# A decoder layer on eight cores: GpSimd adds the epsilons to two variances itself, and two of its steps wait for the normalised context keys

## The chip, the cores and the metric

The kernel runs on all 8 cores of one Trainium2 chip. Its time is that of the slowest core, in device microseconds. TensorE is PE in the profile, VectorE is DVE, ScalarE is ACT, GpSimd is POOL, and SyncE, which starts the loads here, is SP.

## The reference

A decoder layer of three parts works on four sequences of 256 tokens with 256 features: an attention with a gated state over 16 heads, then an attention part, then a feed-forward net with ternary weights. Each is followed by a layer norm without weights. The change is in the second part:

```python
q  = _ln(linear(ln_out, wq),  qln_w, qln_b)      # 16 heads of 128
qx = _ln(linear(ln_out, wqx), qxln_w, qxln_b)
k  = _ln(linear(ln_out, wk),  kln_w, kln_b)      # 8 groups of 128, two query heads each
v  = linear(ln_out, wv)
core = gqa(q, k, v)                              # over the 256 tokens of the sequence
kx, vx = split(cond @ w_kv_x.T)                  # cond: 1601 context rows of 256
kx = _ln(kx, kxln_w, kxln_b)
xout = gqa(qx, kx, vx)                           # over the 1601 context rows
out = fp8(concat(core, xout)) @ wproj
```

`_ln(x)` is (x - mean) / sqrt(var + EPS), with EPS = 1e-5. So there are two normalisations in the group loop that this change touches: that of queries and self keys (6 rows of 128 for each token), and that of the 1601 context keys.

## The kernel before

A core takes one half of a sequence's tokens (128) and the whole context of that sequence. The second part (`attention_two`) runs in raw form: each engine has a program of its own, written out in order, and the engines meet at semaphores. It loops over 8 groups `g` of heads. In the turn of group `g` the attention of `g` is computed and the inputs of group `f = g + 1` are projected and normalised. In the turns 1 to 6 (`project`) the context keys and values of `f` are projected within the turn too, in four pieces `m` of up to four tiles of 128 rows. Those of groups 0 and 1 are made ahead of the loop.

Products in float32 are made from pairs of rounded numbers: a high part, which ACT copies out, and a low part, which is the difference. For the weights of the next group but one GpSimd makes the low parts (`low_group`, L720): part `own` holds the 6 heads of queries, keys and values (128 x 1536), part `ctx` the 2 of context keys and values (128 x 512). For PSUM results and for the queries DVE makes the low parts.

The steps of one turn that the change touches are these:

- Variance of queries and keys. DVE takes the statistics from `qk_raw` (L1170, L1174), adds EPS in place (L1177), and raises `qk_eps`. GpSimd then takes the power -1/2 (`qk_roots`, L873), subtracts the mean (L874), and later scales the rows (`qk_normed`, L879), after which PE turns them (L1405).
- Variance of context keys. ACT drains each piece from PSUM (L957 to L959), DVE sums its squares (L1145), and after the second and fourth piece scales the sum and adds EPS (`x_variance`, L1139), and raises `x_eps`. GpSimd takes the power (`x_roots`, L884). DVE multiplies the raw keys by it (`x_normed`, L1155: 128x1024 for the first half, 128x512 and 65x128 for the second), PE turns them (L1414), ACT copies the high part (L1004), DVE makes the low part (`x_split`, L1161).
- Queries after turning (`qk_split`). DVE makes the low part of the keys (L1182), copies `q_full` to the high part (L1183) and subtracts that for the low part (L1185). PE's first scores of the next turn wait for L1185.
- Output of the self attention. ACT scales it into `y_self`, DVE rounds it to fp8 in three steps (L662, L664, L666), GpSimd finishes (L672, L674). On DVE the three steps stand right behind L1177.

GpSimd's order in a turn `g` with `project` is: scale the self probabilities (L918, L920), low part of the output weights (L888), scale the weights of `f + 1` (L693), low part `own` (L720), fp8 finish (L672, L674), `qk_roots`, `x_roots` for the first half, `qk_normed`, `x_roots` for the second half, low part `ctx` (L720). In the turn of group 6 there is no weight left to split; `hadamard` (L894 to L901) follows instead.

## Time and profile before

| what | value |
|---|---|
| time, median of 3 runs | 466.1 us (465.87 to 467.62) |
| profiled execution: span of its slowest core (core 2) | 463.6 us |
| spans of all cores in it | 458.3 to 463.6 us |
| mean granted TensorE clock, core 2 | 0.931 of full speed |
| PE busy | 386.3 us (83%) |
| DVE busy | 349.2 us (75%) |
| ACT busy | 253.1 us (55%) |
| POOL busy | 233.7 us (50%) |

The profile gives the profiled execution's span, not a device time around it; the span is 2.5 us under the median of the timed runs, and sums below are made on the span and then moved by that 2.5 us. Busy shares are means over the whole span. The second part runs from about 140 to 435 us; a turn of its loop takes 32.9 us (the same GpSimd instruction starts at 247.44 and 280.38 us). A wait is read from the idle time before an instruction and the releaser named with it. A stall inside an instruction is not idle time: it shows as a long duration of an instruction that is short elsewhere.

### The profile page before, as it was taken

The numbers are of one execution on the slowest core, as the hardware profiler recorded it, in microseconds if no ns is written. First come the engines' busy times: TensorE is split into PE (matmuls) and PEld (weight loads), VectorE is DVE, ScalarE is ACT, GpSimd is POOL, SyncE is SP. The second block draws the span as 40 slices with busy tenths as digits, with TensorE's granted clock in tenths as the row PEclk, the third lists the DMA queues.
The fourth block names the chain that finished last, engine by engine and source line by source line (L and its number), as shares of the span: only waits on it lengthen the run. The fifth ranks groups of instructions, "written<-read, shape, count | busy, mean of one in ns | idle before, by whom it ended". The sixth has DMA issues, their size and how long they took to land. (4 is left out here: it accounts for less than half of the span.)

```text
span 463.6 us, 7202 instructions; the slowest of 8 cores (458.3 to 463.6 us)
## 1 busy us (share of the span) xinstructions
PE 386.3 (83%) x2708; PEld 352.0 (76%) x2708; DVE 349.2 (75%) x666; ACT 253.1 (55%) x451; POOL 233.7 (50%) x229
## 2 busy tenths in 40 slices
PE   2997989859778388869989989789989989987582
PEld 2996878858777387759889889789889889977441
DVE  2367769697557977796998998798998998786644
ACT  3437263602514436665857677467777766765132
POOL 1527658241832366684745836645827823661220
PEclk9999999979779779898999999899999999998875
DMA  8622523010004310200501403201051111001000
GB/s 222 231 94 72 189 107 136 2 47 0 1 0 115 129 78 0 92 2 0 228 1 46 182 1 115 114 1 47 1 182 47 40 76 47 1 1 45 1 0 11
DMA packets 7377, 31.35 MB, mean 68 GB/s; under 512 B 2096, under 2 KB 2224, under 8 KB 5040
## 3 DMA queue, kind: packets, MB, share of 16 engines
q1 hardware_dynamic: 7344, 30.91, 19.1%
q8 instruction: 21, 0.34, 0.3%
q14 instruction: 12, 0.10, 0.1%
HBM read 30.77 MB, written 0.13 MB: 67 GB/s over the span
## 5 line engine op out<-in xcount | busy, mean ns | idle before, releaser
L135 PE MATMUL b_slot<-wb_hi,ctx_features_hi 128*128 128x256 f32 (+1 forms) x208 | 60.8, 292 | 5.2 <-DVE pT_lo L1220 4.1
L136 PE MATMUL b_slot<-wb_lo,ctx_features_hi 128*128 128x256 f32 (+1 forms) x208 | 59.5, 286 | 0.0
L137 PE MATMUL b_slot<-wb_hi,ctx_features_lo 128*128 128x256 f32 (+1 forms) x208 | 58.9, 283 | 0.0
L720 POOL TENSOR_TENSOR wb_lo<-wb_raw,wb_hi 128x1536 fp32r<-128x1536 f32 (+1 forms) x16 | 38.6, 2417 | 13.4 <-ACT wb_hi L714 13.4
L135 PEld LDWEIGHTS b_slot<-wb_hi,ctx_features_hi 128*128 128x128 f32 (+1 forms) x208 | 39.3, 189 | 6.4 <-DVE pT_lo L1220 5.1
L1016 ACT ACTIVATE probs_cross<-b_slot,mxx 128x1024 f32<-128x1024 f32 (+1 forms) x32 | 29.4, 925 | 19.8 <-DVE mxx L1202 19.8
L1198 DVE TENSOR_REDUCE mxp<-b_slot 128x1 f32<-128x1024 f32 (+1 forms) x32 | 30.9, 986 | 12.0 <-PE b_slot L137 12.0
L137 PEld LDWEIGHTS b_slot<-wb_hi,ctx_features_lo 128*128 128x128 f32 (+1 forms) x208 | 39.3, 189 | 0.0
L136 PEld LDWEIGHTS b_slot<-wb_lo,ctx_features_hi 128*128 128x128 f32 (+1 forms) x208 | 39.2, 188 | 0.0
L884 POOL TENSOR_TENSOR rx<-ssq,neg_half 128x8 f32<-128x8 f32 (+1 forms) x16 | 23.4, 1462 | 31.1 <-DVE ssq L1139 31.1
L1220 DVE TENSOR_TENSOR pT_lo<-b_slot,pT_hi 128x1024 fp32r<-128x1024 f32 (+1 forms) x32 | 32.5, 1018 | 7.6 <-ACT pT_hi L1031 7.0
L957 ACT ACTIVATE kx_sq<-b_slot 128x512 f32<-128x512 f32 (+1 forms) x32 | 16.5, 516 | 38.9 <-PE b_slot L137 38.9
L1031 ACT ACTIVATE pT_hi<-b_slot 128x1024 fp32r<-128x1024 f32 (+1 forms) x32 | 27.0, 866 | 14.4 <-PE b_slot L1462 14.4
L135 PE MATMUL b_slot<-pT_hi,vx_hi 128*128 128x256 f32 (+1 forms) x104 | 30.6, 294 | 3.4 <-DVE pT_lo L1220 2.5
L1462 PE MATMUL b_slot<-ident,probs_cross 128*128 128x128 f32 (+1 forms) x208 | 29.5, 291 | 2.1 <-DVE kx_lo L1161 1.2
L135 PE MATMUL b_slot<-kx_hi,qk_hi 128*128 128x512 f32 x64 | 24.0, 374 | 6.2 <-DVE qk_lo L1185 6.0
L136 PE MATMUL b_slot<-pT_lo,vx_hi 128*128 128x256 f32 (+1 forms) x104 | 29.1, 280 | 0.0
L137 PE MATMUL b_slot<-pT_hi,vx_lo 128*128 128x256 f32 (+1 forms) x104 | 29.1, 279 | 0.0
L1155 DVE TENSOR_TENSOR kx_raw<-kx_raw,rx 128x1024 f32<-128x1024 f32 (+2 forms) x24 | 27.9, 1190 | 1.2 <-POOL rx L884 1.1
L1462 PEld LDWEIGHTS b_slot<-ident,probs_cross 128*128 128x128 f32 (+1 forms) x208 | 25.4, 150 | 4.2 <-DVE kx_lo L1161 1.5
L693 POOL TENSOR_SCALAR wb_raw<-wb_raw,head_scale 128x256 f32<-128x256 f32 (+1 forms) x64 | 28.0, 457 | 0.0
L268 POOL TENSOR_TENSOR w_vg_lo<-vg_raw,w_vg_hi 128x2048 fp32r<-128x2048 f32 x4 | 18.2, 4541 | 17.0 <-ACT w_vg_hi L311 17.0
(319 smaller groups left out, 1346.1 us busy)
## 6 DMA issues: line engine op xcount, KB each, us to landing
wb_raw<-dram_w_group SPq DMA_DIRECT2D x8, 1024.0 KB, 8.5
vg_raw<-dram_abc_vg SPq DMA_DIRECT2D x4, 1024.0 KB, 6.7
wp_raw<-dram_w_proj SPq DMA_DIRECT2D x8, 512.0 KB, 3.9
sqk_raw<-dram_abc_sqk SPq DMA_DIRECT2D x3, 768.0 KB, 6.2
wo_raw<-dram_abc_wo SPq DMA_DIRECT2D x4, 512.0 KB, 4.6
ff_raw<-dram_w_gate SPq DMA_DIRECT2D x2, 1024.0 KB, 5.8
ff_raw<-dram_w_up SPq DMA_DIRECT2D x2, 1024.0 KB, 6.4
ff_raw<-dram_w_down SPq DMA_DIRECT2D x2, 1024.0 KB, 6.0
```

What stands on the lines that cost most here:

```text
L135: pe.matmul(out, lh, rh, start=first, stop=False, **kw)
L136: pe.matmul(out, lh, rl, start=False, stop=False, **kw)
L137: return pe.matmul(out, ll, rh, start=False, stop=last, **kw)
L693: last = pool.tensor_scalar(heads, heads, wb["head_scale"][:, kd, j:j + 1], 1.0, ALU.mult, ALU.mult)
L720: pool.tensor_tensor(wb["w"][1][:, :, heads], wb["raw"][g % 2][:, :, heads], wb["w"][0][:, :, heads].bitcast(F32), ALU.subtract).then_inc( ...
L884: pool.tensor_tensor(rx[:, t0:t1], ssq[:, t0:t1], neg_half[:, 0:t1 - t0], ALU.pow).then_inc(s["x_rms"], 1)
L1016: sl.release(act.activation(probs_x[:, n, k0:k1], flat(at("C", g, n, i))[:, 0:k1 - k0], ACT.Exp, bias=mxx[:, n:n + 1], accum_out=smp[:, n, ...
L1031: act.activation(pT[m % 2][0][0:r, 0:n].rearrange("p t n -> p (t n)"), flat(at("T", g, m))[0:r, 0:n * 2 * P], ACT.Copy).then_inc(s["pT_hi" ...
L1155: last = dve.tensor_tensor(kx_raw[0:r, a:a + n], kx_raw[0:r, a:a + n], rx[0:r, a:a + n].unsqueeze(2).broadcast_to([r, n, P]), ALU.mult)
L1198: dve.tensor_reduce(mxp[:, n, i:i + 1], flat(at("C", g, n, i))[:, 0:k1 - k0], AX.X, ALU.max).then_inc(s["max_part"], 1)
L1220: sl.release(dve.tensor_tensor(lo, flat(at("T", g, m))[0:r, 0:n * 2 * P], hi.bitcast(F32), ALU.subtract), "T", g, m)
L1462: last = pe.transpose(ps[0:r, (i * HPG + n) * P:(i * HPG + n + 1) * P], probs_x[:, n, t * P:t * P + r], ident[:])
```

## The change

The two additions of EPS leave DVE and are made by GpSimd, ahead of its powers; the sum for queries and keys goes to a new small tile `qk_var` in place of `qk_mv`. GpSimd has two new waits on `x_normed`, the semaphore that DVE raises after each half of the context keys has been multiplied by its root: one ahead of `qk_normed` (for the first half), one behind `x_roots` for the second half, and so ahead of the low part `ctx` (turns 1 to 5) or of `hadamard` (turn 6).

```diff
+        qk_var = sb("qk_var", [P, 6])
...
             def qk_roots(f):
+                pool.wait_ge(s["qk_stat"], 2 * f + 2)
+                pool.tensor_scalar(qk_var[:], qk_mv[:, :, 1], 1.0, EPS, ALU.mult, ALU.add).then_inc(s["qk_eps"], 1)
                 pool.wait_ge(s["qk_eps"], f + 1)
-                pool.tensor_tensor(qk_rstd[:], qk_mv[:, :, 1], neg_half[:, 0:6], ALU.pow).then_inc(s["qk_rms"], 1)
+                pool.tensor_tensor(qk_rstd[:], qk_var[:], neg_half[:, 0:6], ALU.pow).then_inc(s["qk_rms"], 1)
...
             def x_roots(f, i):
                 t0, t1 = ((0, HALF_TILES), (HALF_TILES, CT))[i]
+                pool.wait_ge(s["x_summed"], UNITS * f + 2 * i + 2)
+                pool.tensor_scalar(ssq[:, t0:t1], ssq[:, t0:t1], 1.0 / P, EPS, ALU.mult, ALU.add).then_inc(s["x_eps"], 1)
                 pool.wait_ge(s["x_eps"], 2 * f + i + 1)
...
                 if project:
                     qk_roots(f)
                     x_roots(f, 0)
+                    pool.wait_ge(s["x_normed"], 2 * f + 1)
                     qk_normed(f)
                     x_roots(f, 1)
+                    pool.wait_ge(s["x_normed"], 2 * f + 2)
...
         def _(dve):
-            def x_variance(f, i):
-                t0, t1 = ((0, HALF_TILES), (HALF_TILES, CT))[i]
-                dve.wait_ge(s["x_summed"], UNITS * f + 2 * i + 2)
-                dve.tensor_scalar(ssq[:, t0:t1], ssq[:, t0:t1], 1.0 / P, EPS, ALU.mult, ALU.add).then_inc(s["x_eps"], 1)
...
             def x_stats(f, m):
...
-                if m % 2:
-                    x_variance(f, m // 2)
...
             def inputs_stats(f):
...
-                dve.wait_ge(s["qk_stat"], 2 * f + 2)
-                dve.tensor_scalar(qk_mv[:, :, 1], qk_mv[:, :, 1], EPS, None, ALU.add).then_inc(s["qk_eps"], 1)
```

GpSimd in the turn of group 1, kernel before, from the low part `own` to the low part `ctx` (in brackets the semaphores waited for; `b_` marks those of this part, `w_` those of the weights):

```order
L720 TENSOR_TENSOR wb_lo<-wb_raw,wb_hi 128x2x768 [waits w_hi_own]
L672 TENSOR_TENSOR wide_self<-y_self,e_self 128x256 [waits b_rounded_s]
L674 TENSOR_TENSOR cat_self<-wide_self,e_self 128x256 [waits b_rounded_s]
L873 TENSOR_TENSOR qk_rstd<-qk_mv,neg_half 128x6 [waits b_qk_eps]
L874 TENSOR_TENSOR qk_raw<-qk_raw,qk_mv 128x768
L884 TENSOR_TENSOR rx<-ssq,neg_half 128x8 [waits b_x_eps]
L879 TENSOR_TENSOR qk_raw<-qk_raw,qk_rstd 128x768 [waits b_qk_centred,b_qk_rms]
L884 TENSOR_TENSOR rx<-ssq,neg_half 128x5 [waits b_x_eps]
L720 TENSOR_TENSOR wb_lo<-wb_raw,wb_hi 128x2x256 [waits w_hi_ctx]
```

GpSimd in the same place, kernel after:

```order
L720 TENSOR_TENSOR wb_lo<-wb_raw,wb_hi 128x2x768 [waits w_hi_own]
L672 TENSOR_TENSOR wide_self<-y_self,e_self 128x256 [waits b_rounded_s]
L674 TENSOR_TENSOR cat_self<-wide_self,e_self 128x256 [waits b_rounded_s]
L874 TENSOR_SCALAR qk_var<-qk_mv 128x6 [waits b_qk_stat]
L876 TENSOR_TENSOR qk_rstd<-qk_var,neg_half 128x6 [waits b_qk_eps]
L877 TENSOR_TENSOR qk_raw<-qk_raw,qk_mv 128x768
L887 TENSOR_SCALAR ssq<-ssq 128x8 [waits b_x_summed]
L889 TENSOR_TENSOR rx<-ssq,neg_half 128x8 [waits b_x_eps]
L882 TENSOR_TENSOR qk_raw<-qk_raw,qk_rstd 128x768 [waits b_qk_centred,b_qk_rms,b_x_normed]
L887 TENSOR_SCALAR ssq<-ssq 128x5 [waits b_x_summed]
L889 TENSOR_TENSOR rx<-ssq,neg_half 128x5 [waits b_x_eps]
L720 TENSOR_TENSOR wb_lo<-wb_raw,wb_hi 128x2x256 [waits w_hi_ctx,b_x_normed]
```

Three small additions have come in, and two instructions, the scaling of the query rows and the low part `ctx`, have the semaphore `b_x_normed` among those they wait for.

DVE in the turn of group 1, kernel before, behind the statistics of queries and keys:

```order
L1174 BN_AGGR qk_mv<-qk_stats 128x2 [waits b_qk_stat]
L1174 BN_AGGR qk_mv<-qk_stats 128x2 x5
L1177 TENSOR_SCALAR qk_mv<-qk_mv 128x6 [waits b_qk_stat]
L662 TENSOR_SCALAR y_self<-y_self 128x256 [waits b_free4]
L664 TENSOR_SCALAR e_self<-y_self 128x256 [waits b_rounded_s]
```

DVE in the same place, kernel after:

```order
L1174 BN_AGGR qk_mv<-qk_stats 128x2 [waits b_qk_stat]
L1174 BN_AGGR qk_mv<-qk_stats 128x2 x5
L662 TENSOR_SCALAR y_self<-y_self 128x256 [waits b_free4]
L664 TENSOR_SCALAR e_self<-y_self 128x256 [waits b_rounded_s]
```

L1177 is gone, and the first fp8 rounding step follows the statistics directly. From L1182 on, DVE's order is the same in both kernels; its lines are two lower in the kernel after.

## Rows read from the trace of the kernel before

**Rows 1.** The page's header: span of the slowest core.
```profile
span 463.6 us, 7202 instructions; the slowest of 8 cores (458.3 to 463.6 us)
```

**Rows 2.** Waits of PE: line waited for, total us, times, longest.
```profile
PE b_slot L135 <- DVE pT_lo L1220: 6.6, 6, 1.8
PE b_slot L135 <- DVE qk_lo L1185: 6.0, 7, 2.0
```

**Rows 3.** Timeline of DVE, group 2: start, us, operation, idle before.
```profile
257.36 2.08 DVE L1177 TENSOR_SCALAR qk_mv<-qk_mv 128x6 f32<-128x6 f32 x1
...
259.36 0.22 DVE L662 TENSOR_SCALAR y_self<-y_self 128x256 bf16<-128x256 bf16 x1
...
266.35 2.48 DVE L1155 TENSOR_TENSOR kx_raw<-kx_raw,rx 128x1024 f32<-128x1024 f32 x1
...
271.18 1.23 DVE L1161 TENSOR_TENSOR kx_lo<-b_slot,kx_hi 128x1024 fp32r<-128x1024 f32 x1 [0.57 <-ACT kx_hi L1004]
...
272.32 1.36 DVE L1155 TENSOR_TENSOR kx_raw<-kx_raw,rx 128x512 f32<-128x512 f32 x2
...
273.61 0.41 DVE L1182 TENSOR_TENSOR qk_lo<-b_slot,qk_hi 128x256 fp32r<-128x256 f32 x1
...
273.94 0.41 DVE L1183 CAST qk_hi<-q_full 128x512 fp32r<-128x512 f32 x1
...
274.38 0.69 DVE L1185 TENSOR_TENSOR qk_lo<-q_full,qk_hi 128x512 fp32r<-128x512 f32 x1
...
281.37 1.23 DVE L1198 TENSOR_REDUCE mxp<-b_slot 128x1 f32<-128x1024 f32 x1 [1.07 <-PE b_slot L137]
```

**Rows 4.** Timeline of POOL in the same turn.
```profile
247.44 0.19 POOL L918 TENSOR_TENSOR wait_carrier<-sms 128x1 f32<-128x1 f32 x1 [7.44 <-DVE sms L1193]
...
255.89 3.53 POOL L720 TENSOR_TENSOR wb_lo<-wb_raw,wb_hi 128x1536 fp32r<-128x1536 f32 x1 [1.60 <-ACT wb_hi L714]
...
266.28 1.47 POOL L879 TENSOR_TENSOR qk_raw<-qk_raw,qk_rstd 128x768 f32<-128x768 f32 x1
...
271.64 1.30 POOL L720 TENSOR_TENSOR wb_lo<-wb_raw,wb_hi 128x512 fp32r<-128x512 f32 x1
```

**Rows 5.** Timeline of PE in the same turn.
```profile
263.86 0.39 PE L135 MATMUL b_slot<-wb_hi,ctx_features_hi 128*128 128x256 f32 x1 [1.03 <-DVE pT_lo L1220]
...
275.13 0.51 PE L135 MATMUL b_slot<-kx_hi,qk_hi 128*128 128x512 f32 x1 [0.62 <-DVE qk_lo L1185]
```

**Rows 6.** Timeline of ACT in the same turn.
```profile
270.12 1.02 ACT L1004 ACTIVATE kx_hi<-b_slot 128x1024 fp32r<-128x1024 f32 x1
```

**Rows 7.** DVE by line and form: count, busy us, mean ns.
```profile
L1177 DVE TENSOR_SCALAR qk_mv<-qk_mv 128x6 f32<-128x6 f32 x8 | 10.9, 1359 | 0.3
```

**Rows 8.** All of L1155: ns min/median/max, first and last start.
```profile
L1155 DVE TENSOR_TENSOR kx_raw<-kx_raw,rx x24: 275/1166/2484, 160.2 to 406.5; 128x1024 f32<-128x1024 f32 x8, 128x512 f32<-128x512 f32 x8, 65x128 f32<-65x128 f32 x8
```

**Rows 9.** Timeline of DVE, turn of group 0.
```profile
188.31 1.09 DVE L1155 TENSOR_TENSOR kx_raw<-kx_raw,rx 128x512 f32<-128x512 f32 x2 [1.06 <-POOL rx L884]
...
198.87 1.47 DVE L664 TENSOR_SCALAR e_self<-y_self 128x256 uint16<-128x256 uint16 x1
...
204.05 2.06 DVE L1183 CAST qk_hi<-q_full 128x512 fp32r<-128x512 f32 x1
...
206.14 1.64 DVE L1185 TENSOR_TENSOR qk_lo<-q_full,qk_hi 128x512 fp32r<-128x512 f32 x1
```

**Rows 10.** Timeline of POOL, turn of group 0.
```profile
186.14 2.13 POOL L884 TENSOR_TENSOR rx<-ssq,neg_half 128x5 f32<-128x5 f32 x1
...
198.78 1.47 POOL L879 TENSOR_TENSOR qk_raw<-qk_raw,qk_rstd 128x768 f32<-128x768 f32 x1
...
202.32 4.91 POOL L720 TENSOR_TENSOR wb_lo<-wb_raw,wb_hi 128x1536 fp32r<-128x1536 f32 x2
```

**Rows 11.** Timeline of POOL, turn of group 6.
```profile
405.27 0.61 POOL L894 CAST wb_lo<-wb_raw 128x512 fp32r<-128x512 f32 x1
```

**Rows 12.** Timeline of DVE, turn of group 6.
```profile
407.26 0.56 DVE L1183 CAST qk_hi<-q_full 128x512 fp32r<-128x512 f32 x1
```

## The prediction

> **What bounds the kernel now.** I read the header, then PE's waits, then the timelines of DVE, POOL, PE and ACT through one steady turn, then the one turn in which POOL's splits stand next to DVE's query split. The slowest core spans 463.6 us [rows 1]. PE is the busiest engine, but it waits for DVE at two places in nearly every turn: for `pT_lo` L1220, 6.6 us in 6 waits, and for `qk_lo` L1185, 6.0 us in 7 [rows 2]. In the turn of group 2 the closed path is this. DVE works without idle to its `pT_lo`, which lets PE start at 263.86 after 1.03 idle [rows 5]. PE then projects and turns the context keys, ACT copies their high part at 270.12 for 1.02 [rows 6], DVE takes it up at 271.18 after 0.57 idle and goes through L1155, L1182, L1183 and L1185 to 275.07 (274.38 + 0.69) [rows 3], and PE starts the next scores at 275.13 [rows 5]. PE's later result is what DVE waits for at 281.37 (1.07 idle) [rows 3], so what PE starts late there reaches DVE. A delay or gain between 271.18 and 275.07 is thus paid in full, one on DVE ahead of 263.86 up to 1.03, and one between 263.86 and 271.18 only if PE or ACT moves.
>
> Three long durations on DVE are stalls behind a POOL instruction. L1177 takes 2.08 for 6 columns and ends at 259.44, where POOL's L720, from 255.89 for 3.53, ends at 259.42. L1155 takes 2.48 and ends at 268.83; POOL's L879 ends at 267.75 [rows 3, 4]. The second L1155, two instructions, takes 1.36 while L720 for `ctx` runs from 271.64 to 272.94 [rows 3, 4]. In each the end is POOL's end plus DVE's own time less about 0.15: for L1177 0.02 = 0.17 - 0.15, and 0.17 follows from its group, 10.9 us in 8 = 5 x 2.08 + 3 x 0.17 [rows 7]. L1182 and L1161, which read one operand from PSUM, show no such stall (L1161, 1.23, beside the same L720) [rows 3, 4].
>
> **The change part by part.**
>
> EPS for queries leaves DVE. It looks like 2.0 us a turn on a path that PE waits for. But the stall is POOL's L720, and what is late next is L662, a constant operation within SBUF as L1177 is. In the turn of group 0 its sister L664 took 1.47 and ended at 200.34, 0.09 behind POOL's L879 (198.78 + 1.47 = 200.25) [rows 9, 10]. So L662 will be held to 259.42 and end at 259.42 + 0.22 - 0.15 = 259.49, where it ended at 259.58 [rows 3]. Gain: 0.09 a turn. The bounds are 0 and 1.03, the PE wait that is there to be had [rows 5]; I take 0.09, which the row of L664 gives.
>
> EPS on POOL. The nearest row is L918, one column, 0.19 [rows 4]; with a handover of 0.06, as from L1185's end to PE (275.07 to 275.13) [rows 3, 5], one addition puts 0.25 into POOL's order, and where POOL was idle only about 0.05, as DVE's step and handover go. Below zero it can't be, as POOL gets work; above, I bound it by L894, 512 columns, at 0.61 [rows 11]. In a steady turn two of them push L884 and so the first L1155 by some 0.2, which the next part covers. In the turn of group 0 it is on the path: L884 at 186.14 lets DVE start L1155 at 188.31 after 1.06 idle [rows 9, 10]: +0.25, and +0.05 for the queries of that turn. Sum 0.3, between 0 and 1.0 for all of the start.
>
> The first new wait (L879 behind the first L1155). L1155 loses its stall, 2.48 to 1.23 (L1161's duration for the same 1024 columns), and L879 starts 1.3 us later. DVE's 1.2 us stay hidden: DVE is then idle for 0.57 + 1.2, because L1161 goes by ACT's copy at 270.12, and that by PE's work since 263.86 [rows 3, 5, 6]. L879 ends at about 269.3, ahead of that copy, so PE's turning of queries behind that of the keys isn't late. Worth 0; if that cover were gone (PE earlier), up to 1.2.
>
> The second new wait (low part `ctx` behind the second L1155). Two things change. L1155's pair falls to 0.69 (L1185, two SBUF inputs of 512 columns) + 0.28 (the 65-row one, 275 ns) - 0.08 overlap = 0.89 [rows 3, 8], a gain of 0.47: it ends at 273.21, and L1183 could start at 273.47. But the split is now released just there. With a handover of 0.06 it runs 273.27 to 274.57 (1.30) [rows 4], over L1183 and L1185. The turn of group 0 shows what this costs: there both splits ran 202.32 to 207.23 beside L1183 and L1185, which took 2.06 and 1.64 instead of 0.41 and 0.69, the second ending 0.55 behind POOL [rows 3, 9, 10]. Here L1183 ends at 274.57 + 0.41 - 0.15 = 274.83, L1185 starts 0.03 later and ends at 274.86 + 0.69 = 275.55 against 275.07: 0.48 later. If L1183 gets in first (its start is only 0.2 behind the split's), it is free at 273.88, the split ends at 275.18 and L1185 at 275.18 + 0.69 - 0.15 = 275.72: 0.65 later. Were neither held, it would be 0.47 earlier. I take 0.51, near the first. Less the 0.09 above, a turn is 0.42 longer, and there are five such turns (1 to 5): 2.1 us.
>
> What is queued behind the waiting instruction on POOL is its step for the next turn, which waits 7.44 idle at 247.44 [rows 4], so 1.6 us later costs nothing there; the load that needs the split's release has a turn of time.
>
> In turn 6 `hadamard` is held back instead. L1183 took 0.56 beside it already [rows 12]; behind L894's 0.61 [rows 11] it ends about where it did. I take 0.1, between 0 and 0.6.
>
> Here a rule can be weighed. Rows: two of POOL's instructions hold DVE to their very end, and L1161 and L1182 pass. The Trainium skill, "SBUF — State Buffer", section "Who interferes with whom", says that VectorE and GpSimd share a port pair as an exclusive lock, taken for a whole instruction by whoever issues first, and that a VectorE instruction with one SBUF input outside the two-port modes isn't in it. The trace agrees: 259.44 against 259.42 [rows 3, 4]. By its issue order POOL, earlier by 0.2 us, wins, and the turn costs 0.48 - 0.09; if order were settled the other way, 0.65 - 0.09.
>
> **Sum.** 463.6 + 2.1 + 0.3 + 0.1 = 466.1 us of span; moved by the 2.5 us between this span and the median of 466.1, 468.6 us, 0.54% slower.
>
> **The rivals.**
>
> A, the split doesn't hold the query copy: POOL starts it late or only after both. Then each of five turns gains 0.47 + 0.09 = 0.56: -2.8 + 0.4 = -2.4, 463.7 us. It is this side from the point at which the hold on L1183 and L1185 together is under 0.5 us. For it: the new wait is one more thing that POOL must pass. Against: group 0's 2.06 and 1.64 [rows 9].
>
> B, L1177's stall really goes, since L662 isn't held. PE then gains its 1.03 in five turns: -5.2 + 5 x 0.51 + 0.4 = -2.2, 463.9 us. For it: L662 was never seen long. Against: L664 [rows 9], and L662 never before stood under an L720.
>
> C, more is held: L1183 goes first and L1185 waits out the split in all turns, 5 x 0.56 = 2.8, and `hadamard` and the start cost their upper parts, 0.6 and 0.5: +3.9, 470.0 us. For it: the 0.2 us between the two starts is no more than one handover.
>
> D, the delay at 275.13 isn't passed on, for PE makes it up at 263.86 or ACT is what ends last: only the start is left, +0.4, 466.5 us. Against: PE's result is waited for 1.07 at 281.37 [rows 3].
>
> **How the numbers follow.** Forecast 0.57, with a range of its own of 467.4 to 469.8; A 0.10, B 0.05, C 0.18, D 0.10. Half a per cent is 2.3 us, 463.8 to 468.4, and is about what a measurement of this kernel can tell from no change. The forecast lies just past it: 0.34 slower, 0.23 within. C adds 0.17 slower. A and B straddle the other edge, 0.09 faster, 0.06 within; D is within. Slower 0.50, same 0.40, faster 0.10. The range for 8 in 10 takes in most of A to D: 464.2 to 470.4.
>
> **What would show it.** L662 for `y_self` at about 2.1 us in the turns where L1177 had 2.08; the 1024-column L1155 at 1.23; its second pair at 0.9; then L1183 at about 1.4 (or, in C's way, 0.4 with L1185 at 1.8) beside a POOL L720 that starts within 0.1 of the end of L1155; PE's wait for L1185 up from 6.0 to some 8 us; DVE idle between the first L1155 and L1161 near 1.8 in sum; and turns 33.3 us long instead of 32.9. The forecast is wrong if L1183 and L1185 stand at 0.41 and 0.69 (A), if L662 stands at 0.22 and DVE's earlier end takes PE's wait for L1220 away (B), or if the turns aren't longer though both are held (D).

## The result, and the profile after

The kernel after takes 471.8 us (median of 7 runs, 469.28 to 477.02), beside 467.3 us (median of 7 runs, 465.87 to 468.07) for the kernel before. The ratio is 1.0088, with a 95% interval of 1.006 to 1.0116: slower by 0.88%, where 0.54% was forecast. The sign held. The median lies above the predicted range, which ended at 470.4 us.

The profiled execution of the kernel after took 473.7 us with a median granted clock of 0.928 on the cores of one die and 0.944 on the other; such executions are left out of the ratios, whose remaining five have a median of 470.7 us, and the rows below are from core 7, on the second die.

The header of the page after:

```profile
span 471.9 us, 7207 instructions; the slowest of 8 cores (459.5 to 471.9 us)
```

What PE waits for in the kernel after (line waited for, total us, times, longest):

```profile
PE b_slot L135 <- DVE qk_lo L1183: 10.8, 7, 2.1
...
PE b_slot L135 <- DVE pT_lo L1218: 7.4, 7, 1.5
```

L1183 is what L1185 was before. The wait for the low part of the queries has gone from 6.0 us to 10.8 in seven waits; the wait for `pT_lo` is about what it was, 7.4 in seven instead of 6.6 in six [rows 2]. DVE in the turn of group 1 of the kernel after (start, us, operation, idle before):

```profile
218.34 2.25 DVE L662 TENSOR_SCALAR y_self<-y_self 128x256 bf16<-128x256 bf16 x1
...
227.82 1.23 DVE L1155 TENSOR_TENSOR kx_raw<-kx_raw,rx 128x1024 f32<-128x1024 f32 x1 [0.67 <-POOL rx L889]
...
232.21 1.22 DVE L1161 TENSOR_TENSOR kx_lo<-b_slot,kx_hi 128x1024 fp32r<-128x1024 f32 x1 [1.15 <-ACT kx_hi L1011]
233.35 0.88 DVE L1155 TENSOR_TENSOR kx_raw<-kx_raw,rx 128x512 f32<-128x512 f32 x2
...
234.48 0.41 DVE L1181 CAST qk_hi<-q_full 128x512 fp32r<-128x512 f32 x1
234.93 1.65 DVE L1183 TENSOR_TENSOR qk_lo<-q_full,qk_hi 128x512 fp32r<-128x512 f32 x1
```

POOL beside it:

```profile
216.99 3.53 POOL L720 TENSOR_TENSOR wb_lo<-wb_raw,wb_hi 128x1536 fp32r<-128x1536 f32 x1 [1.60 <-ACT wb_hi L714]
...
222.72 0.20 POOL L874 TENSOR_SCALAR qk_var<-qk_mv 128x6 f32<-128x6 f32 x1
...
225.87 0.20 POOL L887 TENSOR_SCALAR ssq<-ssq 128x8 f32<-128x8 f32 x1
226.15 1.64 POOL L889 TENSOR_TENSOR rx<-ssq,neg_half 128x8 f32<-128x8 f32 x1
229.13 1.47 POOL L882 TENSOR_TENSOR qk_raw<-qk_raw,qk_rstd 128x768 f32<-128x768 f32 x1 [1.34 <-DVE kx_raw L1155]
...
234.31 1.72 POOL L720 TENSOR_TENSOR wb_lo<-wb_raw,wb_hi 128x512 fp32r<-128x512 f32 x1 [2.04 <-DVE kx_raw L1155]
```

And PE:

```profile
224.88 0.39 PE L135 MATMUL b_slot<-wb_hi,ctx_features_hi 128*128 128x256 f32 x1 [1.03 <-DVE pT_lo L1218]
...
236.63 0.50 PE L135 MATMUL b_slot<-kx_hi,qk_hi 128*128 128x512 f32 x1 [1.57 <-DVE qk_lo L1183]
...
238.08 0.63 PE L136 MATMUL b_slot<-kx_lo,qk_hi 128*128 128x512 f32 x1
...
271.49 0.50 PE L135 MATMUL b_slot<-kx_hi,qk_hi 128*128 128x512 f32 x1 [1.57 <-DVE qk_lo L1183]
```

Four things stand there. `y_self` is now held where L1177 was. Both products on the context keys have lost their stall: 2.48 and 1.36 before [rows 3], 1.23 and 0.88 now. The low part of the queries takes 1.65 instead of 0.69, because the split of the `ctx` weights runs beside it, and PE starts the scores after 1.57 idle instead of 0.62 [rows 5]. From the start after `pT_lo` to the scores PE's stretch is 236.63 - 224.88 = 11.75 us, where it was 275.13 - 263.86 = 11.27 [rows 5]: 0.48 longer.

The fourth is 0.63 for a matmul of 512 columns. The same instruction takes 0.39 in the next turn of this core. The two stretches, from just ahead of the scores of the groups 2 and 3 (window, us, then busy time and count of PE, weight load, DVE, ACT and POOL, granted clock, DMA share, GB/s):

```profile
233.00:241.00 8.00, 6.19 (x31) 5.20 (x30) 6.21 (x10) 4.07 (x7) 1.72 (x1) 0.79 0.01 2
268.00:276.00 8.00, 6.19 (x44) 5.41 (x42) 7.64 (x12) 4.95 (x10) 1.72 (x1) 1.00 0.01 2
```

In the first PE is granted 0.79 of full speed over the stretch, which is the mean of a part at 2.4 GHz (1.00 up to 236.6 and again from 241) and a part at 1.2 GHz (0.50 from 238 to 239); in the second it is 1.00 throughout. PE had been idle for 1.57 us ahead of the scores both times.

Where the time went is best seen by turns. A turn is the time from one start of DVE's maximum over the self scores to the next. Mean over the 8 cores of the profiled executions, in us:

| turn of group | before | after | change | range after |
|---|---|---|---|---|
| 0 | 28.7 | 30.9 | +2.1 | 28.5 to 32.6 |
| 1 | 33.0 | 34.0 | +1.0 | 33.3 on four cores, 34.8 on four |
| 2 | 32.9 | 33.6 | +0.7 | 33.4, one core 35.0 |
| 3 | 35.7 | 35.8 | +0.1 | 34.9 to 37.9 |
| 4 | 32.9 | 33.6 | +0.7 | 33.4, one core 35.0 |
| 5 | 32.9 | 34.8 | +1.8 | 34.9 to 35.0, one core 33.45 |
| 6 | 31.5 | 31.2 | -0.3 | 31.2 |

Three sums stand in this table. A steady turn (1, 2, 4, 5) at full clock is 0.50 longer, 33.44 instead of 32.94 (the first of them 0.3: 33.3 instead of 33.0), which makes about 1.8 us in four. Thirteen of the 32 steady turns of the 8 cores are a further 1.5 us longer, 34.9, and none was so before: 13 x 1.5 / 8 = 2.4 us a core. Six of the thirteen are on cores 0 to 3 and seven on cores 4 to 7, and each of them has a mean granted clock of 0.95, where the other nineteen have 1.00. And the turn of group 0 has 2.1 more.

The seven turns together are 6.1 us longer in the mean over the cores, more than the 0.88% or 4.1 us of the timed executions. In this one execution the cores came to their first turn 1.6 us earlier than in that of the kernel before (179.4 instead of 180.9 us in the mean, single cores from 176 to 185 in both); no run shows that the change does this. The table says in which turns the time goes, and not to a tenth how much.

### The profile page after: what moved, and what is told of

It is laid out like the page before. It is cut to its first block and busy times, and to the rows that moved or that the text cites. A ratio compares the mean times of both kernels' runs of the same rounds, so it can differ in the third digit from the quotient of the medians.

```text
span 471.9 us, 7207 instructions; the slowest of 8 cores (459.5 to 471.9 us)
## 1 busy us (share of the span) xinstructions
PE 390.6 (83%) x2708; PEld 356.7 (76%) x2708; DVE 342.1 (73%) x642; ACT 252.9 (54%) x451; POOL 240.7 (51%) x253
## 5 line engine op out<-in xcount | busy, mean ns | idle before, releaser
L720 POOL TENSOR_TENSOR wb_lo<-wb_raw,wb_hi 128x1536 fp32r<-128x1536 f32 (+1 forms) x16 | 40.8, 2556 | 22.5 <-ACT wb_hi L714 12.3
L1196 DVE TENSOR_REDUCE mxp<-b_slot 128x1 f32<-128x1024 f32 (+1 forms) x32 | 30.9, 986 | 13.2 <-PE b_slot L137 13.2
L1023 ACT ACTIVATE probs_cross<-b_slot,mxx 128x1024 f32<-128x1024 f32 (+1 forms) x32 | 29.4, 925 | 19.2 <-DVE mxx L1200 19.2
L1218 DVE TENSOR_TENSOR pT_lo<-b_slot,pT_hi 128x1024 fp32r<-128x1024 f32 (+1 forms) x32 | 31.9, 1014 | 4.8 <-ACT pT_hi L1038 4.7
L135 PE MATMUL b_slot<-kx_hi,qk_hi 128*128 128x512 f32 x64 | 25.5, 398 | 11.0 <-DVE qk_lo L1183 10.8
L136 PE MATMUL b_slot<-pT_lo,vx_hi 128*128 128x256 f32 (+1 forms) x104 | 29.1, 280 | 0.0
L1460 PE MATMUL b_slot<-ident,probs_cross 128*128 128x128 f32 (+1 forms) x208 | 26.9, 274 | 1.9 <-DVE kx_lo L1161 1.0
L1460 PEld LDWEIGHTS b_slot<-ident,probs_cross 128*128 128x128 f32 (+1 forms) x208 | 23.2, 141 | 3.5 <-DVE kx_lo L1161 1.3
L136 PE MATMUL b_slot<-kx_lo,qk_hi 128*128 128x512 f32 x64 | 25.2, 394 | 0.0
L137 PE MATMUL b_slot<-kx_hi,qk_lo 128*128 128x512 f32 x64 | 25.1, 398 | 0.0
```

The costliest lines, as they stand in the source:

```text
L135: pe.matmul(out, lh, rh, start=first, stop=False, **kw)
L136: pe.matmul(out, lh, rl, start=False, stop=False, **kw)
L137: return pe.matmul(out, ll, rh, start=False, stop=last, **kw)
L720: pool.tensor_tensor(wb["w"][1][:, :, heads], wb["raw"][g % 2][:, :, heads], wb["w"][0][:, :, heads].bitcast(F32), ALU.subtract).then_inc( ...
L1023: sl.release(act.activation(probs_x[:, n, k0:k1], flat(at("C", g, n, i))[:, 0:k1 - k0], ACT.Exp, bias=mxx[:, n:n + 1], accum_out=smp[:, n, ...
L1196: dve.tensor_reduce(mxp[:, n, i:i + 1], flat(at("C", g, n, i))[:, 0:k1 - k0], AX.X, ALU.max).then_inc(s["max_part"], 1)
```

## Experiments

All ratios are to the kernel before, with their 95% interval; the turns are read from one profiled execution of each kernel. Turns are in us, read as in the table above, and "steady" means the turns 1, 2, 4 and 5. Half a per cent remains the bound of what is told from no change.

### The parts of the steady turn

**Both additions, no wait.** On GpSimd, in the kernel after:

```diff
                     x_roots(f, 0)
-                    pool.wait_ge(s["x_normed"], 2 * f + 1)
                     qk_normed(f)
                     x_roots(f, 1)
-                    pool.wait_ge(s["x_normed"], 2 * f + 2)
```

> The kernel after without both new waits on x_normed: GpSimd adds the epsilons, and nothing else is changed. Theory 1 (the second wait is the cost: the context split runs beside DVE's query split and, through PE's longer wait for it, TensorE's clock falls in some turns): steady turns of 32.8 to 33.0 us, DVE's query low part back at 0.69 us, PE's wait ahead of the scores back at 0.6 us, no fall of the clock in the turns of groups 1, 2, 4 and 5, and a median within 1 us of before. Theory 2 (GpSimd's additions are the cost: they push its roots, and DVE waits for them): the query low part is at 0.69 too, but the median is 3 to 4 us over before, with turns of 33.3 us and more. Either way y_self's first rounding step stands at 2.1 to 2.3 us in place of the addition's 2.08.

Measured: 472.0 us, ratio 1.009 [1.0064, 1.0117]; steady turns 33.4 to 33.55, so +0.56. The low part is back at 0.69, and still the turn is longer. DVE on core 0, turn of group 2:

```profile
268.25 2.48 DVE L1153 TENSOR_TENSOR kx_raw<-kx_raw,rx 128x1024 f32<-128x1024 f32 x1 [0.68 <-POOL rx L889]
```

PE on the same core, from its start behind `pT_lo` to the scores, and POOL's split of the `ctx` weights:

```profile
265.30 0.39 PE L135 MATMUL b_slot<-wb_hi,ctx_features_hi 128*128 128x256 f32 x1 [1.03 <-DVE pT_lo L1216]
...
270.87 1.06 PE L1410 MATMUL b_slot<-ident,kx_raw 128*128 128x128 f32 x8 [0.36 <-DVE kx_raw L1153]
...
277.11 0.50 PE L135 MATMUL b_slot<-kx_hi,qk_hi 128*128 128x512 f32 x1 [0.61 <-DVE qk_lo L1181]
```

```profile
273.62 1.30 POOL L720 TENSOR_TENSOR wb_lo<-wb_raw,wb_hi 128x512 fp32r<-128x512 f32 x1
```

The additions make `rx` late: DVE waits 0.68 us for it, where it had no idle ahead of L1155 before [rows 3]. Counted from PE's start behind `pT_lo`, the product starts at 2.95 (268.25 - 265.30) instead of 2.49 (266.35 - 263.86) [rows 3, 5], so it is 0.46 later; the rest of the 0.68 is DVE being free earlier. As the product still has its stall of 2.48, it ends later than PE's projections do, and PE waits 0.36 for it ahead of its turning. The prediction had left that stall uncharged as "hidden"; here the cover is used up.

**Both waits, no addition.** The same two lines added to the kernel before, where DVE keeps its additions:

```diff
                     x_roots(f, 0)
+                    pool.wait_ge(s["x_normed"], 2 * f + 1)
                     qk_normed(f)
                     x_roots(f, 1)
+                    pool.wait_ge(s["x_normed"], 2 * f + 2)
```

> The kernel before with the two new waits on x_normed, the epsilons still on DVE. Theory 1 (the second wait is the cost): steady turns of 33.4 to 33.6 us, the query low part at 1.65 us, some turns of 34.8 with a fallen clock, and a median 3.5 to 4.5 us over before, as the whole change. Theory 2 (GpSimd's additions are the cost): turns of 32.4 to 33.0 us and a median no more than 1 us over before.

Measured: 473.8 us, 1.0129 [1.0089, 1.017], the highest ratio of all runs, together with that of the reordering below. Half of the steady turns are 33.4, the other half 34.65 to 35.1; the turn of group 0 stays at 28.1 to 28.3, one core 29.1. So the waits alone give the 33.4 and the longer steady turns, and the long turn of group 0 isn't theirs. The two parts don't add up in a steady turn. The additions cost 0.56 without the waits, but with the waits they cost next to nothing (33.4 here, 33.44 in the kernel after), though DVE has no idle ahead of its first product here and 0.67 there. The longer steady turns have a lower granted clock here too, 0.94 to 0.96.

**The first wait without the second.** The kernel after without the last line:

```diff
                     x_roots(f, 1)
-                    pool.wait_ge(s["x_normed"], 2 * f + 2)
```

> The kernel after without its second wait: GpSimd's scaling of queries still waits for the first half of the keys, its context split starts where it did before. Theory 1 (only the second wait costs): the 1024-column product on the keys at 1.23 us, the pair behind it at 1.36 again, the query low part at 0.69, turns of 32.9 us, a median within 1 us of before. Rival (the first wait costs as well, because the scaled queries come late to PE): turns of 33.2 us or more and PE idle ahead of its turning of the queries, which before shows none.

Measured: 465.5 us, 0.9939 [0.991, 0.9969], faster than before by just over half a per cent. Steady turns are 32.3 to 32.6, so the first wait takes 0.95 off the 33.5 of the additions alone. It had been worth nothing in the prediction. PE, POOL and DVE on core 0, turn of group 2:

```profile
263.22 0.39 PE L135 MATMUL b_slot<-wb_hi,ctx_features_hi 128*128 128x256 f32 x1 [1.03 <-DVE pT_lo L1217]
...
270.56 1.31 POOL L720 TENSOR_TENSOR wb_lo<-wb_raw,wb_hi 128x512 fp32r<-128x512 f32 x1
...
271.68 0.94 DVE L1154 TENSOR_TENSOR kx_raw<-kx_raw,rx 128x512 f32<-128x512 f32 x2
```

Part of the 0.95 is the first product, which ends early enough again. The other part is the split of the `ctx` weights. Behind PE's start it starts at 7.34 here (270.56 - 263.22), at 7.78 before [rows 4, 5] and at 8.32 with the additions alone (273.62 - 265.30), because DVE, out of its stall sooner, sums the later squares sooner, and GpSimd's second root and its split follow. The split then holds the second pair of products for less long: 0.94 here, 1.36 before [rows 3], 1.49 with the additions alone.

**The split behind the query split.** In the kernel after:

```diff
-                    pool.wait_ge(s["x_normed"], 2 * f + 2)
+                    pool.wait_ge(s["qk_lo"], f + 1)
```

> The kernel after with its second wait on the query low part (qk_lo) in place of x_normed, so that the context split runs behind DVE's query split, not beside it. Theory 1: the product pair at 0.89, the query copy at 0.41 and the query low part at 0.69, PE's wait ahead of the scores 0.6 or less, turns of 32.3 to 32.5 us, no fallen clock in them, and a median 1.5 to 3 us under before. Rival (the split's lateness itself costs, for ACT, PE or the loads wait for it in the next turn): turns of 33.4 us as in the kernel after, with the query low part at 0.69.

Measured: 464.9 us, 0.9947 [0.9926, 0.9967]. Steady turns are 32.4 to 32.55, the low part 0.69. DVE on core 3, turn of group 2:

```profile
265.49 1.23 DVE L1155 TENSOR_TENSOR kx_raw<-kx_raw,rx 128x1024 f32<-128x1024 f32 x1 [0.67 <-POOL rx L889]
...
271.00 0.88 DVE L1155 TENSOR_TENSOR kx_raw<-kx_raw,rx 128x512 f32<-128x512 f32 x2
...
272.58 0.69 DVE L1183 TENSOR_TENSOR qk_lo<-q_full,qk_hi 128x512 fp32r<-128x512 f32 x1
```

Neither product nor the low part is held, and the split, which runs at 273.36 on POOL, costs nothing by coming that late. The second wait therefore wasn't wrong in holding the split back, but in releasing it ahead of DVE's query split instead of behind it. Against the first wait alone it gains almost nothing (0.9947 and 0.9939; 32.5 and 32.55).

PE's stretch from its start after `pT_lo` to the scores gives the same sums: 11.27 before, 11.81 with the additions, 10.85 with the first wait added, 11.75 with the second too, 10.78 with the split last, and 11.74 with both waits and no addition.

**Each addition by itself.** On the kernel before, without waits. Queries and keys:

```diff
 def qk_roots(f):
+    pool.wait_ge(s["qk_stat"], 2 * f + 2)
+    pool.tensor_scalar(qk_var[:], qk_mv[:, :, 1], 1.0, EPS, ALU.mult, ALU.add).then_inc(s["qk_eps"], 1)
...
-    dve.wait_ge(s["qk_stat"], 2 * f + 2)
-    dve.tensor_scalar(qk_mv[:, :, 1], qk_mv[:, :, 1], EPS, None, ALU.add).then_inc(s["qk_eps"], 1)
```

> The kernel before with GpSimd's own addition for queries and self keys alone; no new wait. Theory A (the two additions cost a turn half each): steady turns of 33.1 to 33.3 us (32.94 before, 33.5 with both). Theory B (it is the later of the two that decides): 32.9. In the turn of group 0: 28 to 29.6 us if the addition for the context keys is what pushes the scaling of the self probabilities behind DVE's product, 31 us or more if this one is. y_self's rounding step L662 at 2.1 to 2.3 us either way.

Context keys:

```diff
 def x_roots(f, i):
+    pool.wait_ge(s["x_summed"], UNITS * f + 2 * i + 2)
+    pool.tensor_scalar(ssq[:, t0:t1], ssq[:, t0:t1], 1.0 / P, EPS, ALU.mult, ALU.add).then_inc(s["x_eps"], 1)
...
-                if m % 2:
-                    x_variance(f, m // 2)
```

> The kernel before with GpSimd's own scaling and addition for the context keys alone; no new wait. Theory A: steady turns of 33.1 to 33.3 us. Theory B: 33.5. In the turn of group 0: 31 us or more, the scaling pair of the self probabilities at 1.90 us and 0.27 us behind the carrier, if this addition is what does it there, 28 to 29.6 if not. DVE's addition for the queries stays at 2.08 us.

Measured: queries 466.1 us, 0.9968 [0.9947, 0.9989], which is within what counts as no change; steady turns 33.04 (+0.10), between its two expectations, and turn of group 0 28.0 to 29.4 as before. Context keys 471.8 us, 1.0077 [1.0041, 1.0114]; steady turns 33.23 (+0.29), turn of group 0 29.4 to 32.5. Most of what the additions cost is the second one's. Together they cost more than the sum (0.56 against 0.39). Both sit ahead of the same `rx`, and DVE's idle ahead of the first product is none with the queries' addition, 0.31 with that of the context keys and 0.68 with both.

### The clock in the steady turns

**Eleven turnings ahead of the scores.** If the longer turns come from PE's pause, work in it should end them. The kernel after, with transposes whose result isn't used:

```diff
+                if g > 1:
+                    sl.wait_free(pe, "C", g, 0, 0)
+                    for i in range(11):
+                        pe.transpose(flat(at("C", g, 0, 0))[:, i % 8 * P:(i % 8 + 1) * P], kx_raw[:, i % 8, :], ident[:])
                 scores(g, 0, 0)
```

> The kernel after with eleven extra transposes on PE ahead of the first scores of groups 2 to 7, written into the accumulator that these scores then overwrite: they fill the time in which PE waits for DVE's query low part and change no other engine's order. Theory (the turns of 34.8 to 35.0 us are turns of 33.4 in which TensorE's granted clock falls after 1.57 us of idle, to give 1.2 GHz for some 3.5 us): all of the turns of groups 1, 2, 4 and 5 take 33.3 to 33.6 us, the clock in them is 1.00 of full speed, and the median is 1 to 3 us under the kernel after, 468.5 to 470.5. Rival (the fall of the clock has another cause, for instance the other cores): the same share of turns of 34.8 as in the kernel after, and the same median.

Measured: 468.4 us, 1.0032 [1.0012, 1.0053]. PE on core 2:

```profile
239.11 0.69 PE L1412 MATMUL b_slot<-ident,kx_raw 128*128 128x128 f32 x5 [0.23 <-DVE kx_raw L1155]
239.63 1.37 PE L1513 MATMUL b_slot<-ident,kx_raw 128*128 128x128 f32 x11
241.38 0.50 PE L135 MATMUL b_slot<-kx_hi,qk_hi 128*128 128x512 f32 x1 [0.38 <-DVE qk_lo L1183]
```

The low part still takes 1.65 and the turns 33.3 to 33.45 on all 8 cores; no steady turn is at 34.9, and the granted clock of all 32 is 1.00. The added work makes the kernel faster by 0.56% (1.0088 to 1.0032), as the idle ahead of the scores is 0.38 and not 1.57. That the steady turns of 34.9 are the clock's is shown by this, by the windows above and by the granted clock of each turn.

### The turn of group 0

**An unused tile.** The addition for queries writes a new tile `qk_var`, which shifts the tiles allocated behind it. That shift alone, on the kernel before:

```diff
         qk_stats, qk_mv, qk_rstd = sb("qk_stats", [P, 6, 6]), sb("qk_mv", [P, 6, 2]), sb("qk_rstd", [P, 6])
+        qk_var = sb("qk_var", [P, 6])
```

> The kernel before with the tile qk_var allocated where the kernel after has it, and never used: only addresses behind it move, by 24 bytes a partition. Seen so far: wherever GpSimd has the additions, it starts the scaling of the self probabilities 0.27 us behind the carrier instruction (0.17 before), in the turn of group 0 the second half of that scaling then stands behind DVE's 1024-column product (1.90 us for the two in place of 0.93), and that turn takes 31 to 32.6 us in place of 28 to 29.6. Theory 1 (the addresses do it): distance 0.27, 1.90 us, a turn of group 0 of 31 us or more, and a median 2 to 4 us over before. Theory 2 (the additions do it): distance 0.17, 0.93 us, and a median within 1 us of before.

**The tile last.** The kernel after, with the tile allocated behind `winv`, so that the others stand where they stood before:

```diff
-        qk_var = sb("qk_var", [P, 6])
...
         ff_raw, wsum, winv = sb("ff_raw", [P, KD * FF]), sb("wsum", [P, 4]), sb("winv", [P, 4])
+        qk_var = sb("qk_var", [P, 6])
```

> The kernel after with qk_var allocated behind the last tile of this part, so that all other tiles keep the addresses of the kernel before. Theory 1 (the addresses do it): distance 0.17, the scaling pair 0.93 us, the turn of group 0 at 28 to 29.6 us, and a median 2 to 4 us under the kernel after. Theory 2 (the additions do it, through what GpSimd does ahead of the scaling): distance 0.27, 1.90 us, a turn of 31 us or more and the median of the kernel after.

Measured: the unused tile 466.7 us, 0.9993 [0.9969, 1.0016], turns as before; the tile last 1.0066 [1.0029, 1.0103], with turns of group 0 of 29.4 to 33.2, as after. The addresses of the tiles have nothing to do with it.

The rows at the start of that turn show what does. POOL on core 0 with both additions and no wait:

```profile
183.17 0.21 POOL L923 TENSOR_TENSOR wait_carrier<-sms 128x1 f32<-128x1 f32 x1
183.46 1.90 POOL L925 TENSOR_SCALAR probs_self<-probs_self,sms 128x256 f32<-128x256 f32 x2
```

DVE and PE on the same core:

```profile
183.73 1.28 DVE L1153 TENSOR_TENSOR kx_raw<-kx_raw,rx 128x1024 f32<-128x1024 f32 x1
...
185.50 1.09 PE L1437 MATMUL b_slot<-ident,probs_self 128*128 128x128 f32 x4 [3.16 <-POOL probs_self L925]
```

POOL on core 0 with both waits and no addition:

```profile
182.93 0.19 POOL L918 TENSOR_TENSOR wait_carrier<-sms 128x1 f32<-128x1 f32 x1
183.10 0.93 POOL L920 TENSOR_SCALAR probs_self<-probs_self,sms 128x256 f32<-128x256 f32 x2
```

DVE and PE on that core:

```profile
183.67 1.43 DVE L1157 TENSOR_TENSOR kx_raw<-kx_raw,rx 128x1024 f32<-128x1024 f32 x1
...
184.18 0.63 PE L1443 MATMUL b_slot<-ident,probs_self 128*128 128x128 f32 x4 [1.93 <-POOL probs_self L920]
```

The window 184 to 198 us of the first:

```profile
184.00:198.00 14.00, 12.50 (x55) 12.15 (x56) 6.54 (x23) 5.72 (x12) 6.91 (x13) 0.52 0.21 75
```

and of the second:

```profile
184.00:198.00 14.00, 10.88 (x80) 9.81 (x81) 11.11 (x28) 10.40 (x19) 10.16 (x13) 0.96 0.19 74
```

The pair of scalings takes 1.90 instead of 0.93, because DVE's product of 1024 columns gets in between its two halves; PE waits 3.16 instead of 1.93 and then works at the 1.2 GHz level for nearly the whole window, 55 matmuls in it instead of 80.

The order of the two is settled by three tenths of a microsecond, of two origins. The larger is that DVE's product comes sooner after GpSimd's carrier: 0.56 us here (183.73 - 183.17) and 0.53 to 0.59 on every core of the eight kernels with the addition for context keys on GpSimd, but 0.74 with both waits and no addition (183.67 - 182.93) and 0.73 to 0.77 on every core of the six kernels that keep this addition on DVE. The carrier starts when GpSimd's split of the `own` weights ends. The product follows the scores, and ahead of the self scores PE waits for DVE's last `vx_lo`, which stood behind the addition of 0.17 us. The wait is 0.43 in the kernel before (core 0) and 0.23 with the addition for context keys moved and nothing else (core 2):

```profile
180.34 0.39 PE L135 MATMUL b_slot<-qk_hi 128*128 128x256 f32 x1 [0.43 <-DVE vx_lo L1150]
```

```profile
180.29 0.39 PE L135 MATMUL b_slot<-qk_hi 128*128 128x256 f32 x1 [0.23 <-DVE vx_lo L1145]
```

So with that addition gone from DVE, PE and DVE run 0.2 us ahead of GpSimd. The smaller origin is that GpSimd's scaling starts 0.29 behind the start of its carrier, where it was 0.17. The margin was small: before, the second half of the pair starts some 0.1 us ahead of the product (an estimate from half of the pair's 0.93). The addition for context keys alone has both shifts and the long pair (1.89), that for queries alone has neither (0.96).

What it costs is mostly the clock's. Where the clock didn't fall, the displaced pair made the turn 28.45 long (core 1 of the kernel after, granted clock 1.00), against 28.06 with both waits and no addition (core 1, 1.00 too). PE's wait is 3.15 to 3.19 on all 64 cores of the eight kernels, but only 42 of them have a turn of 30.9 us or more, with a granted clock of 0.77 to 0.89; of the 48 cores of the other six kernels one has (30.94), though the clock of that turn isn't at 1.00 on most of these either (0.81 to 1.00). That the longer pause is what brings the clock down there agrees with this, but no kernel filled this pause.

### Is there time in it?

**The stall gets other work.** The change only moved the stall of L1177 to `y_self`. What if DVE has work there that the split doesn't hold? `output_added` (L1236), the sum of squares (L1147) and the low part of `vx` (L1150) are such work: beside the split they take 0.48, 0.67 and 0.68 us in the kernel below (core 7), as they do elsewhere. The kernel with the split behind the query split, and on DVE:

```diff
+                if project:
+                    output_added(g - 1)
+                    x_stats(f, 0)
                 sl.wait_out(dve, "OS", g)
                 round_fp8_halfway(dve, ys[:], es[:], s["rounded_s"], 5 * g)
                 if not more:
                     break
-                if g:
-                    output_added(g - 1)
-                if project:
-                    x_stats(f, 0)
```

> The kernel of the run e4_split_last, and on DVE the three rounding steps of y_self moved behind output_added and x_stats of the first piece, in turns 1 to 6, so that DVE has work that reads PSUM while GpSimd's own split holds the shared pair. Theory (the stall of L662 is on DVE's path to pT_lo, for which PE waits 1.03 us a turn): L662 at 0.2 to 0.8 us in place of 2.25, PE's wait for pT_lo gone, turns 0.8 to 1.1 us shorter than in e4_split_last (32.5), so 31.4 to 31.8, and a median 3 to 5 us under e4_split_last. Rival (GpSimd's chain or PE ends last anyway): turns above 32.2 us.

Measured: 461.9 us, 0.9894 [0.9859, 0.993]; steady turns 32.2 to 32.3 (one 33.0), and the turn of group 3 falls from 35.45 (on six cores, 33.9 on two) to 32.3. `y_self` takes 0.30. The steady turns gained only 0.2, not the 0.8 to 1.1 expected, which is the rival's way: DVE's idle ahead of the first product grows from 0.68 to 1.47. The gain is in the turn of group 3. There PE has a small product of weight sums that waits for `x_own`, the result of `output_added`, and the split behind the query split still has this wait (core 7):

```profile
286.64 0.38 PE L1536 MATMUL b_slot<-wsum,ones 128*128 128x3 f32 x2 [2.44 <-DVE x_own L1236]
```

This wait is 2.47 to 2.52 on all cores of the kernel before, 2.42 to 2.44 in the kernel after, and there is none with `output_added` ahead of `y_self`'s rounding. The granted clock of that turn, 0.95 on the six cores at 35.45, is 1.00 on all eight at 32.3.

**That order alone**, on the kernel before:

> The kernel before with DVE's order alone changed as in e6_both: output_added and x_stats of the first piece ahead of y_self's rounding. DVE's addition for the queries then still stands ahead of them, beside GpSimd's own split. Theory (it is that addition that is held): it stays at 2.08 us, L662 at 0.2 us, turns of 32.8 to 33.0 us, no change in the median within 1 us, so that the order gains only together with the moved addition. Rival (the order gains by itself): turns of 32.5 us or less.

Measured: 473.4 us, 1.0128 [1.009, 1.0165]; steady turns 34.4 in the main, which neither expectation had. DVE on core 0:

```profile
254.69 2.08 DVE L1177 TENSOR_SCALAR qk_mv<-qk_mv 128x6 f32<-128x6 f32 x1
...
258.27 0.21 DVE L662 TENSOR_SCALAR y_self<-y_self 128x256 bf16<-128x256 bf16 x1
...
265.13 2.48 DVE L1155 TENSOR_TENSOR kx_raw<-kx_raw,rx 128x1024 f32<-128x1024 f32 x1 [1.24 <-POOL rx L884]
```

L1177 stands ahead of the moved work and is still held. DVE gets to `y_self` later for it, GpSimd's chain behind `y_self` is late, and DVE then waits 1.24 us for `rx`. In these kernels the move pays only where the queries' addition has left DVE.

**The best of it.** The kernel with `output_added` and `x_stats` moved into the stall (0.9894), with the scale and addition for context keys back on DVE as in the kernel before:

```diff
-                pool.wait_ge(s["x_summed"], UNITS * f + 2 * i + 2)
-                pool.tensor_scalar(ssq[:, t0:t1], ssq[:, t0:t1], 1.0 / P, EPS, ALU.mult, ALU.add).then_inc(s["x_eps"], 1)
...
+                if m % 2:
+                    x_variance(f, m // 2)
```

> The kernel of the run e6_both with the scaling and epsilon of the context keys' variance back on DVE; GpSimd keeps the addition for queries and keys. Theory (GpSimd's addition for the context keys pushes its root, for which DVE waits 1.48 us ahead of the 1024-column product and then PE 0.70 in e6_both): DVE's wait there 1.2 us or less, PE's 0.5 or less, turns of groups 1 to 5 at 31.8 to 32.1 us in place of 32.3, and, if it is this addition that costs in the turn of group 0 too, that turn at 28 to 29.5 us; median 456 to 460. Rival (the addition for queries is what pushes the chain): turns of 32.2 or more and 460 to 463 us.

Measured: 457.2 us, 0.9785 [0.976, 0.981], faster than both kernels. Steady turns 31.77 (two of 32 are 32.1 and 32.3), that of group 3 31.9, that of group 0 28.0 to 29.5. DVE on core 3:

```profile
255.48 0.30 DVE L662 TENSOR_SCALAR y_self<-y_self 128x256 bf16<-128x256 bf16 x1
...
262.86 1.23 DVE L1160 TENSOR_TENSOR kx_raw<-kx_raw,rx 128x1024 f32<-128x1024 f32 x1 [1.06 <-POOL rx L887]
...
269.11 0.69 DVE L1188 TENSOR_TENSOR qk_lo<-q_full,qk_hi 128x512 fp32r<-128x512 f32 x1
```

PE on the same core:

```profile
269.86 0.50 PE L135 MATMUL b_slot<-kx_hi,qk_hi 128*128 128x512 f32 x1 [0.22 <-DVE qk_lo L1188]
```

No stall behind POOL is left in these rows, and PE's idle ahead of the scores is 0.22.

## Why the prediction was right or wrong

**The stall of L1177: held.** `y_self` took it over, 2.25 us against the predicted 2.1, and PE's wait for `pT_lo` kept its 1.03. Of these 2 us on DVE little was to be had: with the stall filled by other work a steady turn became 0.2 shorter (32.5 to 32.3), and another 0.5 with the addition for context keys back on DVE (31.77).

**The price of an addition on POOL: held.** 0.20 us and a gap of 0.08 (222.72 to 223.00), against 0.25.

**The additions and the first wait: the steps failed, and their errors cancelled in part.** The prediction said that the two additions "push L884 and so the first L1155 by some 0.2, which the next part covers", and that the first wait is "worth 0; if that cover were gone (PE earlier), up to 1.2". The push was 0.46, not 0.2, and cost 0.56 a turn; the first wait was worth 0.95. The cover was gone from the other side: not PE was earlier, but DVE later. Before, the first L1155 ended 4.97 us behind PE's start (268.83 - 263.86) [rows 3, 5], without PE waiting for it; 0.46 later and with the stall kept, it made PE wait 0.36. And the prediction followed the first wait only to L1161, which indeed starts 7.32 behind PE's start before and with the first wait alike; it left out that DVE, sooner out of its stall, releases GpSimd's second root and split sooner (7.34 instead of 7.78). Their sum, -0.39, is a gain that the forecast didn't have. These sizes hold for the parts put in one behind the other; in another order they come out otherwise, for with both waits in place the additions cost nearly nothing (33.4 and 33.44).

**The second wait: the duration held, its order and its size didn't.** The pair fell to 0.88 (0.89 predicted). But the cast (L1183 before, L1181 after) went first at 0.41, where 1.4 was forecast for it, and the low part (L1185 before, L1183 after) waited out the split with 1.65. That is rival C's order. Per turn the second wait cost 0.89 (32.55 to 33.44) against the 0.51 taken and the 0.65 of C's order, because in the kernel with the first wait alone the pair had hardly any stall left to lose: it took 0.94 there, not 1.36. The 0.89 is the low part's 1.65 - 0.69 = 0.96 less the pair's 0.06, near enough. Most of the 0.47 that the prediction booked as a gain of this wait had come with the first wait already.

**The sum of a steady turn: right in size, by steps that weren't.** +0.50 measured at full clock, +0.42 forecast, +0.56 by C. Additions +0.56, first wait -0.95, second wait +0.89. The agreement is luck: two steps that missed by +0.56 and -0.95 stand against one that missed by 0.38 (0.89 instead of 0.51). The forecast also counted the turn of group 3 as a fifth such turn; at full clock it went from 34.6 to 34.9.

**The clock: missing from the sum.** This is the step that failed most. The prediction forecast that PE's wait ahead of the scores would grow, and priced only the wait; the clock behind it was put at nothing without a reason. 13 of 32 steady turns then paid 1.5 us more for matmuls at the 1.2 GHz level, 2.4 us a core; the filled pause took all of it away. The trace of before had the price in the turn of group 3, which took 36.1 on six cores with a granted clock of 0.95 and 34.6 on two with 1.00. On core 2 the clock fell right behind a wait of PE of 2.49 us (PE, then the granted clock of two stretches, third from the right):

```profile
293.44 0.39 PE L1538 MATMUL b_slot<-wsum,ones 128*128 128x3 f32 x2 [2.49 <-DVE x_own L1238]
```

```profile
290.00:292.00 2.00, 0.94 (x7) 0.54 (x5) 1.97 (x6) 1.46 (x4) 2.00 (x1) 1.00 1.04 438
294.00:296.00 2.00, 2.00 (x11) 2.00 (x10) 1.74 (x6) 0.32 (x1) 2.00 (x3) 0.50 0.04 12
```

**The start: a term mis-sized.** "Sum 0.3, between 0 and 1.0 for all of the start." It was 2.1 in the mean over the cores and up to 4. The prediction priced the added instruction where it stands in the row, and not what is displaced on POOL when DVE, rid of its own addition, runs 0.2 us ahead: half of `probs_self` fell behind a product of DVE, and PE, after a pause of 3.16 instead of 1.93, worked at the lower level of the clock for 10 us or more on most cores (a granted clock of 0.79 to 0.84 over a turn of 31 to 32.6 us).

**Turn 6: wrong in sign.** -0.3 instead of +0.1. The low part did take 0.98 instead of 0.76, but the first wait took the other stall away: 31.70 with the additions alone, 31.41 with the first wait, 31.18 with both.

**The rivals.** A fell with the row of the low part (1.65), B with that of `y_self` (2.25). D fell with the turns: what is late at the scores is paid. C had the order of the two instructions and, with 470.0 us, the nearest time; by 466.1 x 1.0088 = 470.2 us on the scale of its runs it was 0.2 off. But C's time isn't confirmed by that: it was to come from five turns of 0.56 and from upper parts of 0.6 and 0.5, and it came from four turns of 0.50 or less, from the clock and from the turn of group 0. No rival had the clock.

**Left open.** Why the addition for context keys makes GpSimd's scaling start 0.29 instead of 0.17 behind its carrier: the addresses of the tiles are excluded, nothing else was tried, and which of the two shifts alone would displace the pair isn't shown. And why the clock falls in some turns with 1.57 us of idle and not in the next with the same idle. Shorter idle ended it; which of the turns will have it, the runs don't tell.

## What to carry to other kernels

A wait that keeps GpSimd's work off one instruction of DVE can put it on the next ones: the split belonged behind the last instruction it can hold (0.9947), or where it was, without a wait (0.9939), but not behind the first (1.0088). When an instruction stands in another engine's stall, taking it away moves the stall; ask what can run there unheld, and move that (0.9947 to 0.9894). An instruction taken off one engine lets that engine run ahead of the others: see what stands within a few tenths of a microsecond of it. Where a change lengthens a pause of PE, price the matmuls behind it at both levels of the clock, not only the pause.

## What the runs showed of the hardware

**Who gets the shared port.** In the turn shown above, POOL's split has its start recorded at 234.31 and DVE's cast at 234.48, yet the cast took its plain 0.41 and the split was stretched from 1.30 [rows 4] to 1.72, by about the cast. The low part behind it was then held: it ended at 236.58, which is POOL's end at 236.03 plus its own 0.69 less 0.14. The Trainium skill, "SBUF — State Buffer", section "Who interferes with whom", lets whoever issues first have the pair for the whole instruction. That one waits for the other in full agrees with these rows; that the first is the one with the earlier recorded start doesn't, by 0.17 us.

**A pause costs twice.** Behind the same 1.57 us of idle, a matmul of 512 columns took 0.39 where the granted clock stayed at 1.00 and 0.63 where it had fallen to 0.50. Eleven transposes whose result isn't used made the kernel 0.56% faster.

**Three tenths of a microsecond.** Without an addition of 0.17 us DVE's product came 0.18 us sooner after GpSimd's carrier, and GpSimd's scaling started 0.12 later behind that carrier. Together this turned a pair of 0.93 into one of 1.90 on every core, and a turn of group 0 of 28.1 into one of up to 32.6.
